# The last weighted sum, divided between VectorE and GpSimd, with loads and stores on two queues

**Profiler page.** One profiled execution on the slowest core, in us unless ns is written; L12 is line 12 of the kernel. 1 busy time (PEld: TensorE's weight loads), 2 busy tenths in 40 slices (PEclk: granted clock), 3 DMA queues, 4 the chain that ended last, 5 costly groups with the idle time before them and its releaser, 6 DMA issues.

```text
span 499.0 us, 8334 instructions
## 1 busy us (share of the span) xinstructions
PE 449.4 (90%) x2867; PEld 298.9 (60%) x2867; DVE 302.9 (61%) x847; ACT 268.4 (54%) x484; POOL 124.4 (25%) x154
## 2 busy tenths in 40 slices
PE   6978999799799999999998989899999988989970
PEld 6958899664344444438996863334444425879960
DVE  4655867377878888642543678888887732212223
ACT  4752555665457666875636236576566672025530
POOL 8473005006283110100100300111110032603460
PEclk9999999999989999989999999999999989799995
DMA  8869445019201000000002300521080000040003
GB/s 293 337 235 247 134 141 152 16 33 337 65 21 52 17 9 1 0 2 1 1 0 80 96 1 16 156 53 32 12 341 1 0 23 10 11 109 11 14 21 128
DMA packets 28321, 40.05 MB, mean 80 GB/s; under 512 B 3877, under 2 KB 19872, under 8 KB 27768
## 3 DMA queue, kind: packets, MB, share of 16 engines
q1 hardware_dynamic: 26088, 35.54, 21.9%
q0 software_dynamic: 2192, 3.97, 2.5%
HBM read 27.40 MB, written 13.39 MB: 82 GB/s over the span
## 4 chain that ended last, share of the span: by engine, by line
PE 68%; DVE 13%; ACT 7%; issue 4%; DMA 4%; POOL 2%; DVEq 1%; POOLq 0%; SPq 0%; ACTq 0%
PE PS L532 13%; PE PS L566 11%; DVE mx L1391 7%; PE PS L806 5%; PE PS L551 4%; PE PS L705 4%; PE PS L427 4%; PE PS L846 4%; PE PS L837 3%; PE PS L713 3%; PE PS L696 2%; DMA wa<-wa_dram 2%; ACT wb L984 2%; PE PS L680 1%; PE PS L682 1%
## 5 line engine op out<-in xcount | busy, mean ns | idle before, releaser
L1391 DVE TENSOR_REDUCE mx<-PS 128x1 f32<-128x512 f32 x256 | 161.6, 684 | 37.1 <-PE PS L532 36.8
L532 PE MATMUL PS<-Kp,Qs 128*128 128x512 f32 x256 | 96.7, 453 | 8.1 <-DVE mx L1391 5.9
L532 PEld LDWEIGHTS PS<-Kp,Qs 128*128 128x128 f32 x256 | 42.2, 188 | 74.1 <-issue 36.2
L984 ACT ACTIVATE wb<-PS 128x1024 f32<-128x1024 f32 x64 | 61.9, 1024 | 29.7 <-PE PS L551 29.7
L984 ACT ACTIVATE wc_late<-PS 128x1024 f32<-128x1024 f32 x64 | 61.9, 1021 | 28.2 <-PE PS L551 28.1
L1757 POOL CAST Kp<-Ks 32x512 fp32r<-32x512 f32 x48 | 29.1, 607 | 134.5 <-PE PS L551 87.8
L551 PE MATMUL PS<-Qm,Kp 32*128 32x512 f32 x256 | 35.4, 500 | 2.5 <-ACT Qm L974 1.0
L1099 ACT ACTIVATE work<-PS,late 128x160 f32<-128x160 f32 x64 | 19.8, 396 | 32.9 <-PE PS L837 32.9
L566 PE MATMUL PS<-wb,v_c 128*16 128x512 f32 x256 | 34.5, 611 | 1.2 <-ACT wb L984 1.2
L566 PE MATMUL PS<-wc_late,v_c 128*16 128x512 f32 x256 | 35.3, 625 | 0.0
L1298 DVE SCALAR_TENSOR_TENSOR x_tok<-PS,cw,x_tok 128x128 f32<-128x128 f32 x64 | 18.0, 344 | 27.9 <-PE PS L806 27.9
(11 more groups left out here) (287 smaller groups left out, 727.3 us busy)
## 6 DMA issues: line engine op xcount, KB each, us to landing
wa<-wa_dram SPq DMA_DIRECT2D x8, 514.0 KB, 10.5
wa<-wc_dram SPq DMA_DIRECT2D x2, 2048.0 KB, 11.6
wc_late<-wc_dram SPq DMA_DIRECT2D x2, 2048.0 KB, 10.8
wb<-wb_dram SPq DMA_DIRECT2D x8, 256.0 KB, 3.2
y_pairs<-work SPq DMA_DIRECT2D x28, 64.0 KB, 2.8
late<-late_dram SPq DMA_DIRECT2D x1, 1508.0 KB, 8.2
Ks<-k_parts SPq DMA_DIRECT2D x28, 48.0 KB
Qs<-q_parts SPq DMA_DIRECT2D x28, 48.0 KB
```

The lines of the kernel that those rows point to most:

```text
L532: filled(mm(p, Qs[:, G % 3, qt * P:(qt + 1) * P], Kp[:, G % 3, j, :], start=True, stop=True), (L, "max", G, qt, j))
L984: A(E4[L][:, 2 * (i % 2) + jp, :, :], p, ACT.Exp, scale=float(HD[L]) ** -0.5).then_inc(taken[f"s{jp}"], 1)
L1391: V.reduce_max(mx[:, G % 2, qt, j:j + 1], p, AX.X).then_inc(taken[filled_at[key][0]], 1)
```

**Old kernel.**

| what | before |
|---|---|
| device time, median of 3 (lowest to highest) | 502.93 us (501.58 to 507.87) |
| the profiled execution: its time, its span | 500.87 us, 499.0 us |
| VectorE busy, GpSimd busy | 61%, 25% of the span |
| VectorE's idle time ahead of the last sum | 8.5 us, ended by the load of a chunk |
| output store, from being asked for to landing | 1.8 us median, 2.1 us longest |
| DMA queue of SyncE in the stretch 489 to 499 us | busy for 48.9% of the 16 DMA engines' time |

**Computes.**

```python
x = x + L0_ffn(L0_cond(x, cond), ...)
x = x + L1_ffn(L1_cond(x, cond), ...)
return x

def L1_ffn(x, router_w, router_b, w1, b1, w2, b2):
    ...
    h = gelu(einsum('ecd,edf->ecf', packed, w1) + b1[:, None, :])
    expert_out = einsum('ecf,efd->ecd', h, w2) + b2[:, None, :]
    eflat = expert_out.reshape(E * capacity, d)
    gathered = eflat[clip(slot, 0, E * capacity - 1)]       # two rows of 128 for each token
    w = (gates.reshape(-1) * kept)[:, None]                 # one weight for each such row
    out = (gathered * w).reshape(tokens, k, d).sum(axis=1)
    return out.reshape(B, S, d)
```

**Change tried.** Chunk 2 of the sum goes to GpSimd, which multiplies the chunk's 512 columns by the weights in one instruction, in place, and then adds the first and the second row of each token to `x1` in two instructions of 256 columns. VectorE sums chunks 0, 1 and 3 as before. The queue of SyncE asks for the loads and stores of chunks 0 and 3; that of ScalarE, which was not used for transfers, for those of chunks 2 and 1, in this order. Each chunk has an `out_ready` semaphore of its own.

```diff
+        half_summed = sem("half_summed")
-        out_ready, out_done = sem("out_ready"), sem("out_done")
+        out_ready, out_done = [sem(f"out_ready{c}") for c in range(NT // 2)], sem("out_done")
...
+        BY_POOL, BY_SP, BY_ACT = 2, (0, 3), (2, 1)
...
+            act.wait_ge(eo_out, 16 * NST)
+            for c in BY_ACT:
+                act.dma_start(got[:, 2 * c:2 * c + 2, :, :].rearrange("p t k d -> p t (k d)"),
+                              pair_d.rearrange("(t p k) d -> p t (k d)", p=P, k=2)[:, 2 * c:2 * c + 2, :]
+                              ).then_inc(got_in[c], 16)
+            for c in BY_ACT:
+                act.wait_ge(out_ready[c], 1)
+                act.dma_start(out_d[:, 2 * c:2 * c + 2, :], x1[:, 2 * c:2 * c + 2, :]).then_inc(out_done, 16)
...
             for c in range(NT // 2):
+                if c == BY_POOL:
+                    continue
                 dve.wait_ge(got_in[c], 16)
...
-                last.then_inc(out_ready, 1)
+                last.then_inc(out_ready[c], 1)
...
             sp.wait_ge(eo_out, 16 * NST)
-            for c in range(NT // 2):
+            for c in BY_SP:
                 sp.dma_start(got[:, 2 * c:2 * c + 2, :, :].rearrange("p t k d -> p t (k d)"),
...
-            for c in range(NT // 2):
-                sp.wait_ge(out_ready, c + 1)
+            for c in BY_SP:
+                sp.wait_ge(out_ready[c], 1)
                 sp.dma_start(out_d[:, 2 * c:2 * c + 2, :], x1[:, 2 * c:2 * c + 2, :]).then_inc(out_done, 16)
...
+            pool.wait_ge(got_in[BY_POOL], 16)
+            pair = slice(2 * BY_POOL, 2 * BY_POOL + 2)
+            weighted = got[:, pair, :, :]
+            gates = gate[:, :, pair].rearrange("p k t -> p t k").unsqueeze(3).to_broadcast([P, 2, 2, D])
+            nc.gpsimd.tensor_tensor(weighted, weighted, gates, ALU.mult).then_inc(half_summed, 1)
+            for k in range(2):
+                pool.wait_ge(half_summed, k + 1)
+                last = nc.gpsimd.tensor_tensor(x1[:, pair, :], x1[:, pair, :], weighted[:, :, k, :], ALU.add)
+                if k == 0:
+                    last.then_inc(half_summed, 1)
+            last.then_inc(out_ready[BY_POOL], 1)
```

**Forecast.** The prediction took VectorE's sums, the loads landing nearly as late, and the last store to set the end; 1.2 - 0.5 - 0.3 = 0.4 us of gain gave 502.4 us, range 500.6 to 504.4 us.

**After the run.** The kernel now needs 0.54% more time.

The changed kernel took 505.73 us (median of 42 runs, 500.77 to 514.57) and the kernel before 502.72 us (median of 42, 498.32 to 510.72). The ratio is 1.0054, with a 95% interval of 1.0036 to 1.0073, which is 1.8 to 3.7 us more, about 2.7 us (502.7 x 0.0054). The comparison leaves disturbed runs out, so it is a little smaller than the difference of the medians.

What follows compares the result with a forecast made beforehand.

Steps and rivals of the forecast that it cites:

- a gain of some 0.4 us: Last stage: 1.2 us saved on VectorE, less 0.5 for chunk 0 and 0.3 for chunk 1 landing later.
- Within 2%: Whole kernel: the case that the time changes by no more than 2% either way, given a chance of 0.98.
- ends near 495.7 us with its handovers, before VectorE: Final sum: GpSimd's multiply and two additions take 2.7 us from a landing at 492.8 us.
- VectorE saves 1.2 us, as four of its sixteen sums go: Final sum: four of VectorE's sixteen sums go, 4.79 x 4/16 = 1.2 us saved.
- mutual slowing: Final sum, strongest way to slower: GpSimd's share takes twice 2.7 us, end near 504.9 us; slower by over 2%: 0.01.
- Two queues delay the first chunk by 0.5 us, and chunk 1's landing costs 0.3 us more: Result-row loads: chunks 0 and 2 share the transfer, 0.5 us; chunk 1 as ScalarE's second load may cost 0.3 us.
- GpSimd's store, and the one behind it on ScalarE's queue, land before the last store: Output stores: GpSimd's store, then chunk 1's on ScalarE's queue, both land before the last one; no size given.

**Why the prediction was wrong.**

The prediction said 502.4 us, within 500.6 to 504.4 us, a gain of some 0.4 us (502.93 less 0.4 would be 502.5); measured were 505.73 us, and 2.7 us more than before by the ratio. "Within 2%" was right, which says little, as the whole stage is 10 of 500 us; the sign and the range were wrong.

**The main cause, shown: GpSimd's closing drain became the last thing to end.** In every trace an engine's program ends with a drain and then a barrier of all engines. GpSimd's drain ended 5.4 us after its last instruction in all six traces, be that an indirect DMA, a tensor operation or a memset. Before the change this ran from 488.0 us (its last indirect DMA) to 493.4 us, beside the loads and VectorE's sums. With a share of the final sum it runs from 496.7 to 502.1 us, while the last output store is in at 500.8 us. The drain was moved alone by adding one 0.10 us memset on GpSimd behind the last sum: the kernel became 0.8% slower (0.45% to 1.16%), with every VectorE sum at its old 0.35 us and the stores in as before. In us from when the first load is asked for, one trace each:

| kernel | GpSimd's last instruction ends | its drain ends | stores in | span ends |
|---|---|---|---|---|
| before | -1.2 | 4.3 | 9.4 | 9.8 |
| the change | 6.6 | 11.9 | 10.7 | 12.2 |
| before, with a late memset on GpSimd | 7.8 | 13.2 | 9.5 | 13.4 |
| the change, but VectorE sums all four chunks | -1.1 | 4.2 | 10.7 | 11.1 |
| the change, but loads and stores on one queue | 7.9 | 13.3 | 10.3 | 13.5 |
| the change, half of VectorE's sums left out | 6.3 | 11.7 | 9.0 | 12.0 |

The span ends 0.2 to 0.4 us after the later of the drain and the stores in all six. The sum of the changed kernel is thus: chunk 2 lands 3.9 us in, GpSimd's three instructions take 2.6 us, its drain 5.4 us, the barrier 0.2 us: 12.1 us, where 12.2 were measured and 9.8 before. That explains 2.4 of the 2.7 us; the interval of the timed difference (1.8 to 3.7 us) holds it, and the other 0.3 us are open.

The drain is not the only loss, only the one that ends last. The stores themselves were in 1.3 us later than before (10.7 against 9.4 us). Had the drain cost nothing, the stage would have ended near 10.7 + 0.4 = 11.1 us, an estimate from the table, which is still 1.3 us longer than before; the drain adds the last 1.1 us. So two parts of the forecast failed, and either alone would have turned its gain into a loss.

**The step that failed** is the one that said GpSimd "ends near 495.7 us with its handovers, before VectorE", and therefore does not set the end. Its work was sized well (2.64 us against 2.7 forecast), and it did end before VectorE, at 496.7 against 498.9 us. But an engine's end is not where its last instruction ends. The prediction put nothing behind GpSimd's last instruction but its store. The 5.4 us were in the trace of the kernel before, as a closing row of GpSimd (485.5 + 7.9 = 493.4 us, against 488.0 us for its last instruction) that costs nothing there.

**The second step that failed: VectorE saves 1.2 us, as four of its sixteen sums go.** The sums did go, but those that ran beside GpSimd were held up: 1.15, 0.88 and 0.88 us in place of 0.35. Twelve sums ended 8.8 us after the first load was asked for, and so did all sixteen when GpSimd had no share and the two queues stayed, with no sum above 0.352 us. Part of that hold-up covers a wait: chunk 1 landed 5.3 us in, so without GpSimd VectorE would have waited for it for about 0.75 us. The prediction named mutual slowing only as the rival, and had GpSimd's work doubled and setting the end; it was VectorE that gave way, and GpSimd kept its speed. The Trainium skill (SBUF — State Buffer, "SBUF: two separate sides") says that VectorE and GpSimd share a pair of SBUF ports, held as an exclusive lock for a whole instruction, and that a VectorE instruction with two SBUF inputs takes part in it against a GpSimd instruction that reads SBUF. The trace agrees in the main: VectorE's sums read `got` and `x1`, and the one that started at 494.09 us, 0.03 us after GpSimd's multiply, ended 0.14 us after it. The sum beside GpSimd's first addition is recorded as starting 0.01 us ahead of it (495.17 against 495.18 us) and still ended after it, so the recorded starts do not show which of the two got the pair first; that the port is the cause was not tested by a run of its own. The hold-up does not set the end of the changed kernel: with half of VectorE's remaining sums left out, VectorE was done 2.1 us sooner and the stage was only 0.3 us shorter.

**Two queues delay the first chunk by 0.5 us, and chunk 1's landing costs 0.3 us more: right in kind, with the second term too small.** Chunk 0 landed 3.3 us after being asked for, 2.8 before; in the other two kernels with two queues it took 3.1 and 3.0 us. With all sums on VectorE and two queues the wait for chunk 1 was 0.74 us, where 0.3 was forecast. In that trace the sums began 0.4 us later than before (3.2 against 2.8 us after the first load was asked for), and with the wait that is 1.1 of the 1.2 us by which its stage is longer (11.1 against 9.8 us); its timed ratio was 1.0026 (0.9982 to 1.0071), no difference that these can prove. The four loads together were in a little sooner, the last one 5.3 us after the first was asked for, against 5.8 us before, but the ones that VectorE needs first came later. The Trainium skill (DMA: Bandwidth & Descriptors, "Issuing engines are not separate DMA queues") says that transfers started by several engines interleave on the same 16 DMA engines and only the time to issue them is saved. The trace agrees: the four requests took 0.97 us in place of 1.90 us, and chunk 0, with chunk 2 asked for beside it, took longer.

In the changed kernel the 0.74 us wait does not show, as VectorE is held up over that time. With GpSimd's share and one queue the stage took 13.5 us, 1.3 us more than with two, because chunk 2 then landed at 5.2 us and not at 3.9.

**GpSimd's store, and the one behind it on ScalarE's queue, land before the last store: right.** ScalarE's second store was asked for at 497.8 us and took at most 1.9 us, so it was in by 499.7 us; SyncE's last was in at 500.8 us.

**What to carry to other kernels.**

Count an engine's end as its last instruction plus its closing drain: for GpSimd 5.4 us here, for VectorE 0.1 us or less. An idle GpSimd is free help only while its work ends that long before the last store lands; here that left it an estimated 1.2 us after the first chunk had landed (stores in at 9.4, less 5.4 and 2.8). Before work is divided between VectorE and GpSimd, see whether VectorE's instructions read two SBUF tensors, as these sums do, and count on one of them for each GpSimd instruction while GpSimd runs, as measured here. When loads are divided over two queues, ask which chunk is needed first: here all of them together were in 0.5 us sooner, and the first one was 0.5 us later.

**What the runs showed of the hardware.**

- GpSimd's closing drain ended 5.4 us after its last instruction in all six traces, be it an indirect DMA, a tensor operation or a memset of 128x1. SyncE's took 7 ns, and ScalarE's, where its last work was a DMA request for a store, 0.15 us.
- With GpSimd at work, a 128x128 sum on VectorE took up to 1.17 us in place of 0.35 us, and one was done for each GpSimd instruction in the changed kernel, while GpSimd's two additions took the same 0.72 us as its 256-column subtractions earlier in the kernel, which had none of these sums beside them.
- GpSimd's multiply of 512 columns by a broadcast weight took 1.04 us, less than the 1.28 us of its 512-column subtraction with a converted output.
- The profile names the last link of the closing barrier (TensorE's queue) and not the engine that was late; the starts and durations of the closing rows tell it.
